# Stores moved in among the operand loads, four chunks and the last stretch before the layers: a float32 kernel bound by TensorE

## The chip, the cores and the metric

The kernel runs as one program on one core of a Trainium2 chip. The metric is the device time of one execution in microseconds (us). A core has five engines that run side by side and meet at semaphores: TensorE (PE in the profile, with its weight loads as PEld), VectorE (DVE), ScalarE (ACT), GpSimd (POOL) and SyncE (SP). Here SP issues every DMA, in one queue, in the order of its program; 16 DMA engines carry them out.

## The reference

Four sequences of 512 rows with 512 features go through one attention block with two feed-forward networks, and then through three layers with expert weights. All is float32. Cut to what matters:

```
attn     = softmax(q @ k.T * scale) @ v ; attn_out = attn @ Wp + bp
cms_out  = gelu(attn_out @ cW1 + cb1) @ cW2 + cb2 + one_hot(code)     # 512 -> 2048 -> 512
modifier = gelu(concat(attn_out, cms_out) @ mW1 + mb1) @ mW2 + mb2    # 1024 -> 2048 -> 512
y0       = clip(x + cms_out + modifier, 0, 1)
three times: h = gelu(y @ W_down[e] + b_down[e]) @ W_up[e] + b_up[e]  # 512 -> 256 -> 512
             y = layernorm(y + h) * gamma[e] + beta[e]
```

## The kernel before

Every float32 product is made of three matmuls of fp32r parts: each operand is split into a high part (rounded by ScalarE) and a low part (what VectorE finds is left), and `mm3` (line 739) multiplies high by high, high by low and low by high.

After the attention block the two feed-forward networks run over two pairs of sequences. Each pair has eight chunks; chunks 0 to 7 belong to the first pair (sequences 0 and 1), chunks 8 to 15 to the second. The first network (cW) takes chunks 0 to 3 and 8 to 11, the second (mW) chunks 4 to 7 and 12 to 15. The up part of a chunk uses Strassen's scheme with seven products in place of eight: a product is six matmuls of 128x512 on one weight operand of 256 KB, `ring[n % 6]`. The products are numbered through the whole program: 14 in the up part of chunks 8 to 11, 28 in chunks 12 to 15. The up part is followed by a down part: in chunks 0 to 11 eight steps of 12 matmuls (`down_chunk`), in chunks 12 to 15 another 14 products (`down_products`).

The weight operands of chunks 0 to 7 are made by ScalarE and VectorE and stored in DRAM (`up_operands`); from chunk 8 on SP loads them back into the ring of six. `load_operand(r)` (line 528) waits until product r - 6 has been used, and product r waits for the landing. So a load is issued five products before its product starts. In chunks 8 to 11 ScalarE and VectorE make the operands of the down products of chunks 12 to 15 in twelve buffers `stage`, and SP stores them (`store_operand`, line 519, 14 of them in each chunk).

In the same four chunks SP also moves: raw weights (`raw_piece`, 512 KB, shown as `rawp`, and `down_weights`, 256 KB, shown as `wraw`), and the first pair's y0. For y0, x is loaded into `xs` in four pieces of 512 KB (`x_piece`), VectorE adds and clips it (`y0_add`, `y0_clip`), SP spills it in four pieces (`y0_piece`) and, split in high and low (`first_pair_y0_hi`, `first_pair_y0_lo`), in eight pieces more (`y0_split_piece`). In chunk 15 SP loads what the three layers need first: the split y0 (`split_rows`), the weights of unit 0 and 1 (`unit_down`, `unit_up`; a unit is one layer of one sequence), four bias rows `bup0`, and y0 itself (`res`).

What sets the order is the program of each engine as it is written out by hand: each engine runs its instructions in order, and where a wait is not met, all behind it waits too. In SP's program of a chunk (lines 615 to 643) the 14 loads of the up part come one after another, and the stores of the chunk's operands 5 to 13 and the y0 pieces come after the last load, when TensorE is in the down part and takes nothing from the ring.

## Time and profile before

| | |
|---|---|
| median of 3 runs | 1187.41 us (1186.87 to 1187.45) |
| profiled execution | 1187.45 us, of which the span is 1185.6 us |
| PE busy | 1168.5 us of the span (99%), 5280 matmuls |
| DVE, ACT, POOL busy | 65%, 45%, 14% |
| DMA | 250.73 MB, mean 211 GB/s |
| granted TensorE clock | 0.998 |

The span runs from the first to the last instruction; the 1.85 us between it and the execution's own time lie around it. TensorE is the engine that sets the end: the chain of work that ended last consists of PE for 91%. So a change can gain only what PE stands idle, and costs what idle time it adds to PE.

### The profile page before, as it was taken

The numbers are of one execution on the slowest core, as the hardware profiler recorded it, in microseconds if no ns is written. First come the engines' busy times: TensorE is split into PE (matmuls) and PEld (weight loads), VectorE is DVE, ScalarE is ACT, GpSimd is POOL, SyncE is SP. The second block draws the span as 40 slices with busy tenths as digits, with TensorE's granted clock in tenths as the row PEclk, the third lists the DMA queues.
The fourth block names the chain that finished last, engine by engine and source line by source line (L and its number), as shares of the span: only waits on it lengthen the run. The fifth ranks groups of instructions, "written<-read, shape, count | busy, mean of one in ns | idle before, by whom it ended". The sixth has DMA issues, their size and how long they took to land.

```text
span 1185.6 us, 15568 instructions
## 1 busy us (share of the span) xinstructions
PE 1168.5 (99%) x5280; PEld 965.8 (81%) x5280; DVE 765.2 (65%) x1351; ACT 532.2 (45%) x964; POOL 162.6 (14%) x146
## 2 busy tenths in 40 slices
PE   9999999999999999999999999999999999999997
PEld 7888888888888788888888888888888887788886
DVE  6345386766677866656667577676464636777885
ACT  5434354563544534243435534533131313357886
POOL 1332230000000000000000000000000000349981
PEclk9999999999999999999999999999999999999999
DMA  5764453446554727272799688747767779937644
GB/s 206 271 217 162 167 186 126 160 142 223 214 177 159 269 98 255 99 252 97 260 386 335 223 289 298 245 155 192 229 195 229 195 193 316 321 137 223 220 161 177
DMA packets 113014, 250.73 MB, mean 211 GB/s; under 512 B 13333, under 2 KB 13333, under 8 KB 109607
## 3 DMA queue, kind: packets, MB, share of 16 engines
q1 hardware_dynamic: 112934, 249.73, 62.5%
q8 instruction: 43, 0.70, 0.2%
q14 instruction: 37, 0.30, 0.1%
HBM read 154.25 MB, written 95.43 MB: 211 GB/s over the span
## 4 chain that ended last, share of the span: by engine, by line
PE 91%; DVE 5%; DMA 2%; ACT 1%; issue 1%; POOL 0%; POOLq 0%; SPq 0%; DVEq 0%; ACTq 0%
PE psum L742 87%; PE psum L1002 2%; DMA ring<-down_operands 1%; DVE c_op L1595 1%; PE psum L793 1%; PE psum L776 1%; DMA res<-y_spill 1%; DVE a_op L1408 1%; DMA prep<-wdu_dram 0%; PE psum L789 0%; DVE res L1687 0%; DVE sm L1823 0%; DMA wqk_raw<-wqk_dram 0%; DVE ring L1485 0%; DVE z L1817 0%
## 5 line engine op out<-in xcount | busy, mean ns | idle before, releaser
L742 PE MATMUL psum<-a_op,ring 128*128 128x512 f32 x1344 | 316.5, 389 | 0.3 <-DVE w_t L1527 0.3
L742 PEld LDWEIGHTS psum<-a_op,ring 128*128 128x128 f32 x1344 | 252.2, 188 | 53.1 <-DVE w_t L1527 0.8
L742 PE MATMUL psum<-g_hl,w_hl 128*128 128x512 f32 x1152 | 263.6, 389 | 0.4 <-DVE w_hl L1546 0.4
L742 PEld LDWEIGHTS psum<-g_hl,w_hl 128*128 128x128 f32 x1152 | 216.1, 188 | 46.0 <-DVE w_hl L1546 0.8
L742 PE MATMUL psum<-c_op,ring 128*128 128x512 f32 x672 | 163.3, 390 | 0.4 <-DVE c_op L1595 0.2
L742 PEld LDWEIGHTS psum<-c_op,ring 128*128 128x128 f32 x672 | 125.9, 188 | 27.8 <-DVE c_op L1595 1.8
L1157 ACT ACTIVATE g<-g,sm 128x512 f32<-128x512 f32 x96 | 69.5, 724 | 137.4 <-DVE g L1533 67.1
L1553 DVE TENSOR_TENSOR g_hl<-g,g_hl 128x512 fp32r<-128x512 f32 x96 | 66.2, 689 | 51.5 <-ACT g_hl L1180 50.6
L1137 ACT CAST ring<-asum 128x256 fp32r<-128x256 f32 x96 | 38.5, 404 | 104.1 <-PE psum L742 76.1
L1180 ACT CAST g_hl<-g 128x512 fp32r<-128x512 f32 x96 | 58.6, 618 | 52.9 <-PE psum L742 52.9
L1898 POOL MEMSET acc_u<- 128x1024 f32 x1 | 1.0, 954 | 592.5 <-DVE w_hl L1546 592.5
L742 PE MATMUL psum<-dg,ring 128*128 128x512 f32 x336 | 77.4, 390 | 2.3 <-DMA ring<-down_operands 2.3
L742 PEld LDWEIGHTS psum<-dg,ring 128*128 128x128 f32 x336 | 62.9, 188 | 16.2 <-DMA ring<-down_operands 3.1
L742 PE MATMUL psum<-wu,h_hl 128*128 128x512 f32 x288 | 68.4, 393 | 0.0
L742 PE MATMUL psum<-yT,wd 128*128 128x512 f32 x288 | 67.9, 391 | 0.0
L1892 POOL TENSOR_TENSOR prep<-prep 128x512 f32<-128x512 f32 x36 | 50.2, 1401 | 128.5 <-ACT prep L1042 128.5
L742 PEld LDWEIGHTS psum<-yT,wd 128*128 128x128 f32 x288 | 53.7, 188 | 11.4 <-DMA wd<-wdu_split 0.4
L742 PEld LDWEIGHTS psum<-wu,h_hl 128*128 128x128 f32 x288 | 53.3, 188 | 10.7
L1566 DVE TENSOR_TENSOR res<-psum,res 128x512 f32<-128x512 f32 x72 | 48.6, 690 | 17.0 <-PE psum L742 17.0
L1164 ACT COPY u_t<-psum 128x512 f32<-128x512 f32 x32 | 18.7, 585 | 89.6 <-PE psum L742 89.6
L1485 DVE TENSOR_TENSOR ring<-asum,ring 128x256 fp32r<-128x256 f32 x96 | 40.2, 421 | 26.4 <-ACT ring L1137 25.9
L1521 DVE TENSOR_TENSOR v_t<-psum,u_t 128x512 f32<-128x512 f32 x32 | 22.1, 691 | 50.5 <-PE psum L742 50.4
(149 smaller groups left out, 1596.0 us busy)
## 6 DMA issues: line engine op xcount, KB each, us to landing
up_operands<-ring SPq DMA_DIRECT2D x168, 256.0 KB, 2.7
ring<-up_operands SPq DMA_DIRECT2D x168, 256.0 KB, 3.0
wdu_split<-prep SPq DMA_DIRECT2D x36, 512.0 KB, 2.9
down_operands<-stage SPq DMA_DIRECT2D x56, 256.0 KB, 4.3
ring<-down_operands SPq DMA_DIRECT2D x56, 256.0 KB, 2.9
rawp<-up_w_dram SPq DMA_DIRECT2D x24, 512.0 KB, 4.6
wraw<-dn_w_dram SPq DMA_DIRECT2D x48, 256.0 KB, 3.6
wd<-wdu_split SPq DMA_DIRECT2D x12, 1024.0 KB, 8.9
```

The lines of the kernel that those rows point to most:

```text
L742: ins = nc.tensor.matmul(ps, lw(el), rw(er), start=first and i == 0, stop=last and i == 2, skip_group_check=skip)
L776: ins = nc.tensor.transpose(bank[HIGH + d][:, i * P:(i + 1) * P], probs[:, i, d * P:(d + 1) * P], ident[:, :])
L1002: ins = nc.tensor.transpose(tr_bank(u, d)[:, i * P:(i + 1) * P], z[u % 3][:, i, d * P:(d + 1) * P], ident[:, :])
L1137: nc.scalar.copy(aop_dst(n)[:, 0, :], aop_src(n)).then_inc(aop_hi, 1)
L1157: nc.scalar.activation(dst, src, ACT.Gelu, bias=(cb1, mb1)[l][:, t:t + 1]).then_inc(gelu_done, 1)
L1164: nc.scalar.copy(u_t[:, :], bank[4 * q + BANK_OF[P1]]).then_inc(u_done, 1)
L1180: nc.scalar.copy(g_hl[t % GHL][:, 0, :], g[:, q, 2 * row + seq, :]).then_inc(g_hi_done, 1)
L1485: nc.vector.tensor_tensor(aop_dst(n)[:, 1, :], aop_src(n), f(aop_dst(n)[:, 0, :]), ALU.subtract).then_inc(aop_lo, 1)
L1521: nc.vector.tensor_tensor(v_t[:, :], bank[4 * q + BANK_OF[P6]], u_t[:, :], ALU.add).then_inc(comb, 1)
L1553: nc.vector.tensor_tensor(g_hl[t % GHL][:, 1, :], g[:, q, 2 * row + seq, :], f(g_hl[t % GHL][:, 0, :]), ALU.subtract).then_inc(g_lo_done, 1)
L1566: nc.vector.tensor_tensor(dst, bank[4 * seq + m], dst, ALU.add).then_inc(d_evac, 1)
L1892: nc.gpsimd.tensor_tensor(prep[i][:, 1, :], prep[i][:, 1, :], prep[i][:, 0, :], ALU.subtract).then_inc(p_lo, 1)
```

## The change

It changes no matmul and no arithmetic. In chunks 8 to 11 SP stores operand k + 3 right behind the load of step k (k from 2 to 10), the first two `down_weights` of a chunk come at steps 1 and 3, and the pieces of x and y0 come at steps 2, 4, 6 and 8 of the up part: x in chunk 8, the spill in chunk 9, the split pieces in chunks 10 and 11. `y0_add` and `y0_clip` take one each of the eight down steps of chunk 8; the splitting of y0 comes one chunk earlier, through one buffer `y0_hl` for high and low. In chunk 15 the split y0 is loaded in two transfers for each sequence (1024 KB each, before four of 512 KB), the up weights of unit 0 are loaded there too, the four bias rows come together at step 18, and the last part of the split y0 of sequence 1 is now ahead of `res`.

```diff
             def y0_split_piece(k):
-                b, h, e = k // 4, k // 2 % 2, k % 2
-                part = slice(2 * h, 2 * h + 2)
+                b, e, h = k // 4, k // 2 % 2, k % 2
                 sp.wait_ge(y0_lo_done, 2 * b + h + 1)
-                sp.dma_start(y0_split[b, :, e, part, :], xs[:, b, part, :] if e else f(y0_h[:, b, part, :])).then_inc(s_y0split, 16)
+                sp.dma_start(y0_split[b, :, e, 2 * h:2 * h + 2, :], f(y0_hl[:, e, 2 * h:2 * h + 2, :])).then_inc(s_y0split, 16)
...
-            down_weights(4 * NCHUNK)
-            down_weights(4 * NCHUNK + 1)
             for ci in range(NCHUNK, CS):
                 first, ops = aop_at(ci, 0), QC * PROD
                 for k in range(ops):
                     load_operand(first + RING + k)
-                    if AHEAD <= k + 3 < ops:
+                    if k in (1, 3):
+                        down_weights(4 * ci + k // 2)
+                    if k + 3 >= AHEAD:
+                        store_operand(first + 3 + k)
                         pieces_after(first + 3 + k)
-                    if ci == NCHUNK and k in (6, 11):
-                        x_piece(k // 11)
-                    if k == ops - 4:
+                    if k + 3 == ops - 1:
                         down_weights(4 * ci + 2)
+                        break
+                    if ci == NCHUNK and k in (2, 4, 6, 8):
+                        x_piece(k // 2 - 1)
+                    if ci == NCHUNK + 1 and k in (2, 4, 6, 8):
+                        y0_piece(k // 2 - 1)
+                    if ci in (NCHUNK + 2, NCHUNK + 3) and k in (2, 4, 6, 8):
+                        y0_split_piece(4 * (ci - NCHUNK - 2) + k // 2 - 1)
+                for k in range(ops - 3, ops):
+                    load_operand(first + RING + k)
                 down_weights(4 * ci + 3)
-                if ci == NCHUNK:
-                    for k in (2, 3):
-                        x_piece(k)
-                for k in range(AHEAD, ops):
-                    store_operand(first + k)
-                if ci == NCHUNK + 3:
-                    for k in range(4, 8):
-                        y0_split_piece(k)
-                    continue
-                for k in range(AHEAD):
-                    store_operand(first + ops + k)
-                    pieces_after(first + ops + k)
-                    if ci == NCHUNK + 1 and k > 0:
-                        y0_piece(k - 1)
-                    if ci == NCHUNK + 2 and k > 0:
-                        y0_split_piece(k - 1)
-                down_weights(4 * ci + 4)
-                down_weights(4 * ci + 5)
+                if ci + 1 < CS:
+                    for n in range(first + ops, first + ops + AHEAD):
+                        store_operand(n)
+                        pieces_after(n)
...
                 at_ = r - last_up - RING
-                if at_ in (3, 5, 7, 9):
-                    split_rows(0, at_ // 2 - 1)
-                if at_ == 11:
+                if at_ in (3, 6):
+                    split_rows(0, at_ // 3 - 1)
+                if at_ == 9:
                     unit_down(0)
-                if 14 <= at_ < 14 + B:
-                    b = at_ - 14
+                if at_ == 12:
+                    unit_up(0)
+                if at_ == 15:
+                    split_rows(1, 0)
+                if at_ == 18:
                     sp.wait_ge(aop_used, last_up + LAYER_STEPS[1].index((P7, 1)) + 1)
-                    sp.dma_start(bup0[:, b, :], bup_all[bass.ds(ex[b], 1)].to_broadcast([P, V])).then_inc(t_bup0, 16)
-                if at_ in (19, 21):
-                    split_rows(1, at_ // 2 - 9)
+                    for b in range(B):
+                        sp.dma_start(bup0[:, b, :], bup_all[bass.ds(ex[b], 1)].to_broadcast([P, V])).then_inc(t_bup0, 16)
+            split_rows(1, 1)
             sp.wait_ge(s_spill, 16 * 4)
             sp.wait_ge(aop_used, dop_at(NCH - 1, 9) + 1)
             sp.dma_start(res[:, 0, :, :], y0_dram[:, 0]).then_inc(s_y0in[0], 16)
-            for k in (2, 3):
-                split_rows(1, k)
+            unit_down(1)
             sp.wait_ge(aop_used, dop_at(NCH - 1, 11) + 1)
             sp.wait_ge(f_done, 3)
             sp.dma_start(res[:, 1, :, :], y0_dram[:, 1]).then_inc(s_y0in[1], 16)
-            unit_down(1)
-            unit_up(0)
             unit_up(1)
...
             def first_pair_y0_hi(seq, h):
                 act.wait_ge(y0_done, 2 * seq + h + 1)
-                nc.scalar.copy(y0_h[:, seq, 2 * h:2 * h + 2, :], xs[:, seq, 2 * h:2 * h + 2, :]).then_inc(y0_hi_done, 1)
+                if seq:
+                    act.wait_ge(s_y0split, 16 * 4)
+                nc.scalar.copy(y0_hl[:, 0, 2 * h:2 * h + 2, :], xs[:, seq, 2 * h:2 * h + 2, :]).then_inc(y0_hi_done, 1)
...
-                    if ci in (NCHUNK + 2, NCHUNK + 3) and d < 2:
-                        first_pair_y0_hi(ci - NCHUNK - 2, d)
+                    if ci in (NCHUNK + 1, NCHUNK + 2) and d < 2:
+                        first_pair_y0_hi(ci - NCHUNK - 1, d)
...
-                dve.wait_ge(s_xs[2 * seq + h], 16)
+                dve.wait_ge(s_xs, 16 * 4)
...
-                    if ci == NCHUNK and d in Y0_ADD_AT:
-                        y0_add(*divmod(Y0_ADD_AT.index(d), 2))
-                    if ci == NCHUNK + 1 and d < 4:
-                        y0_clip(*divmod(d, 2))
-                    if ci in (NCHUNK + 2, NCHUNK + 3) and 1 <= d <= 2:
-                        first_pair_y0_lo(ci - NCHUNK - 2, d - 1)
+                    if ci == NCHUNK:
+                        (y0_add, y0_clip)[d // 4](d % 4 // 2, d % 2)
+                    if ci in (NCHUNK + 1, NCHUNK + 2) and 1 <= d <= 2:
+                        first_pair_y0_lo(ci - NCHUNK - 1, d - 1)
```

In SP's queue in the up part of chunk 9, before, from the second load on (`ring` the operand loads, `rawp` and `wraw` raw weights, the buffer's number at the end of its name):

```order
L537 DMA ring_106<-up_operands 128x512
L537 DMA ring_107<-up_operands 128x512
L517 DMA rawp_100<-dn_p_dram 128x1024
L537 DMA ring_108<-up_operands 128x512
L537 DMA ring_103<-up_operands 128x512
L537 DMA ring_104<-up_operands 128x512
L537 DMA ring_105<-up_operands 128x512
L537 DMA ring_106<-up_operands 128x512
```

The same place in the changed kernel, from the second load to the fifth (the stores go to `down_operands`, the spill of y0 to `y_spill`):

```order
L536 DMA ring_106<-up_operands 128x512
L542 DMA wraw_101<-dn_w_dram 128x512
L536 DMA ring_107<-up_operands 128x512
L525 DMA down_operands<-stage_116 128x512
L516 DMA rawp_100<-dn_p_dram 128x1024
L597 DMA y_spill<-xs 128x1024
L536 DMA ring_108<-up_operands 128x512
L542 DMA wraw_102<-dn_w_dram 128x512
L525 DMA down_operands<-stage_117 128x512
L536 DMA ring_103<-up_operands 128x512
L525 DMA down_operands<-stage_118 128x512
L597 DMA y_spill<-xs 128x1024
```

Between the loads that came one after another stand now a store each, a piece of y0 behind every second, and two raw weights.

SP's queue at the end of chunk 15, before, from the second load behind the last bias row (`yT` the split y0, `res` y0 itself, `wd` the down weights of a unit):

```order
L537 DMA ring_108<-down_operands 128x512
L650 DMA yT_134<-y_split 128x1024
L537 DMA ring_103<-down_operands 128x512
L537 DMA ring_104<-down_operands 128x512
L650 DMA yT_134<-y_split 128x1024
L707 DMA res<-y_spill 128x2048
L650 DMA yT_134<-y_split 128x1024 x2
L712 DMA res<-y_spill 128x2048
```

And in the changed kernel, from the last of the four bias rows:

```order
L695 DMA bup_139<-bup_dram 128x512
L536 DMA ring_108<-down_operands 128x512
L536 DMA ring_103<-down_operands 128x512
L536 DMA ring_104<-down_operands 128x512
L639 DMA yT_134<-y_split 128x2048
L699 DMA res<-y_spill 128x2048
L648 ISA
L648 DMA wd_138<-wdu_split 128x4x512
L703 DMA res<-y_spill 128x2048
```

All of the second sequence's split y0 is now ahead of the first `res`, half of it was behind.

## Rows read from the trace of the kernel before

**Rows 1.** From the page: busy time of the engines, us (share of the span) and instructions

```profile
PE 1168.5 (99%) x5280; PEld 965.8 (81%) x5280; DVE 765.2 (65%) x1351; ACT 532.2 (45%) x964; POOL 162.6 (14%) x146
```

**Rows 2.** Waits of PE over the whole span: us in total, times, longest

```profile
PE psum L742 <- DMA ring<-down_operands: 2.3, 2, 1.5
...
PE psum L946 <- DMA res<-y_spill: 1.5, 1, 1.5
```

**Rows 3.** Timeline of PE, chunks 8 to 10: start, us, what

```profile
618.27 19.20 PE L742 MATMUL psum<-a_op,ring 128*128 128x512 f32 x84
...
659.07 19.20 PE L742 MATMUL psum<-a_op,ring 128*128 128x512 f32 x84
678.11 21.92 PE L742 MATMUL psum<-g_hl,w_hl 128*128 128x512 f32 x96
699.87 19.20 PE L742 MATMUL psum<-a_op,ring 128*128 128x512 f32 x84
```

**Rows 4.** Timeline of SP's DMA queue, chunks 8 and 9

```profile
660.63 3.04 SPq L537 DMA_DIRECT2D ring<-up_operands  x3
...
664.71 8.48 SPq L537 DMA_DIRECT2D ring<-up_operands  x7
...
679.15 7.83 SPq L526 DMA_DIRECT2D down_operands<-stage  x11
```

**Rows 5.** DMA issues of the page: count, KB each, median us to landing

```profile
ring<-up_operands SPq DMA_DIRECT2D x168, 256.0 KB, 3.0
```

**Rows 6.** Windows, all engines; the last two numbers are the DMA share and GB/s

```profile
600.00:610.00 10.00, 10.00 (x46) 8.29 (x45) 6.08 (x12) 4.34 (x10) 0.00 (x0) 1.00 1.03 409
630.00:640.00 10.00, 10.00 (x45) 8.29 (x45) 6.50 (x11) 5.16 (x10) 0.00 (x0) 1.00 0.94 325
640.00:650.00 10.00, 10.00 (x45) 8.26 (x44) 8.26 (x15) 5.84 (x12) 0.00 (x0) 1.00 1.03 384
860.00:870.00 10.00, 10.00 (x46) 8.29 (x45) 5.67 (x9) 2.15 (x4) 0.00 (x0) 1.00 0.68 189
980.00:985.00 5.00, 5.00 (x23) 4.13 (x22) 3.21 (x6) 1.02 (x2) 0.00 (x0) 1.00 0.96 328
1005.00:1010.00 5.00, 4.10 (x18) 3.38 (x19) 5.00 (x8) 0.00 (x0) 0.00 (x0) 1.00 1.03 384
```

**Rows 7.** Timeline of PE around the end of chunk 15; in brackets the idle time before

```profile
997.27 7.10 PE L742 MATMUL psum<-dg,ring 128*128 128x512 f32 x30 [0.76 <-DMA ring<-down_operands]
...
1005.90 7.13 PE L742 MATMUL psum<-dg,ring 128*128 128x512 f32 x30 [1.52 <-DMA ring<-down_operands]
1014.54 1.97 PE L946 MATMUL psum<-ident,res 128*128 128x128 f32 x16 [1.52 <-DMA res<-y_spill]
...
1029.04 5.61 PE L742 MATMUL psum<-wu,h_hl 128*128 128x512 f32 x24
```

**Rows 8.** The chain that ended last, same stretch: start, us, what

```profile
996.54 9.31 DMA ring<-down_operands
...
1007.65 6.84 DMA res<-y_spill
```

**Rows 9.** Timeline of SP's DMA queue in chunk 15

```profile
977.92 0.38 SPq L650 DMA_DIRECT2D yT<-y_split  x1
...
1014.30 2.60 SPq L666 DMA_DIRECT2D wu<-wdu_split  x2
```

**Rows 10.** Timeline of DVE, up part of chunk 8

```profile
628.94 0.42 DVE L1485 TENSOR_TENSOR stage<-asum,stage 128x256 fp32r<-128x256 f32 x1
```

**Rows 11.** Instructions on the tile xs: ns min/median/max, first and last start

```profile
L1602 DVE TENSOR_TENSOR xs<-res,xs x4: 1219/1219/1220, 645.2 to 653.6; 128x1024 f32<-128x1024 f32 x4
L1607 DVE TENSOR_SCALAR xs<-xs x4: 685/686/687, 682.2 to 688.7; 128x1024 f32<-128x1024 f32 x4
...
L1242 ACT CAST y_h<-xs x4: 1031/1046/1049, 722.5 to 764.5; 128x1024 fp32r<-128x1024 f32 x4
L1614 DVE TENSOR_TENSOR xs<-xs,y_h x4: 1218/1218/1222, 726.0 to 767.6; 128x1024 f32<-128x1024 f32 x4
```

More of the change, by code:

```diff
@@ L192, in build @@
         x_late = at("x_late", 112, [P, DT, S])
-        y0_h = at("y0_h", 72, [P, 2, DT, S], F32R)
+        y0_hl = at("y0_hl", 72, [P, 2, DT, S], F32R)
         yT = [at(f"yT{b}", 16 * b, [P, 2, DT, S], F32R) for b in range(B)]
@@ L327, in build @@
         d_evac = sem("down_bank_added")
-        s_xs = [sem(f"x_of_first_pair_landed_{i}") for i in range(4)]
+        s_xs = sem("x_of_first_pair_landed")
         s_xlate = sem("x_of_second_pair_landed")
@@ L449, in build @@
         DOWN = QC
-        Y0_ADD_AT = 2, 3, 5, 6
         SECOND_PAIR_SUM = {(0, 5): P7, (1, 5): P5, (DOWN, 1): P6, (DOWN, 4): P4}
@@ L592, in x_piece @@
                     sp.wait_ge(aop_used, used_after(NCHUNK - 1, 1, P6))
-                sp.dma_start(xs[:, k // 2, k % 2 * 2:k % 2 * 2 + 2, :], xin[k // 2, :, k % 2 * 2:k % 2 * 2 + 2, :]).then_inc(s_xs[k], 16)
+                sp.dma_start(xs[:, k // 2, k % 2 * 2:k % 2 * 2 + 2, :], xin[k // 2, :, k % 2 * 2:k % 2 * 2 + 2, :]).then_inc(s_xs, 16)
             def y0_piece(k):
@@ L642, in _ @@
-                down_weights(4 * ci + 4)
-                down_weights(4 * ci + 5)
-            def split_rows(b, k):
-                e, part = k // 2, slice(k % 2 * 2, k % 2 * 2 + 2)
+                        break
[5 more added lines that the diff above has]
+                        y0_split_piece(4 * (ci - NCHUNK - 2) + k // 2 - 1)
@@ L648, in split_rows @@
+                for k in range(ops - 3, ops):
+                    load_operand(first + RING + k)
+                down_weights(4 * ci + 3)
+                if ci + 1 < CS:
+                    for n in range(first + ops, first + ops + AHEAD):
+                        store_operand(n)
+                        pieces_after(n)
+            def split_rows(b, e):
                 sp.wait_ge(aop_used, aop_at(NCH - 1, 1) + LAYER_STEPS[1].index((P5, 0)) + 1)
                 sp.wait_ge(s_y0split, 16 * 8)
-                sp.dma_start(f(yT[b][:, e, part, :]), y0_split[b, :, e, part, :]).then_inc(s_yTin[b], 16)
+                sp.dma_start(f(yT[b][:, e, :, :]), y0_split[b, :, e]).then_inc(s_yTin[b], 16)
@@ L961, in t_down_mm @@
                         if m == 0 and u < 2:
-                            pe.wait_ge(s_yTin[u], 64)
+                            pe.wait_ge(s_yTin[u], 32)
                         elif m == 0 and u < B:
@@ L1611, in first_pair_y0_lo @@
                 dve.wait_ge(y0_hi_done, 2 * seq + h + 1)
-                dve.wait_ge(s_spill, 16 * 2 * (seq + 1))
-                part = xs[:, seq, 2 * h:2 * h + 2, :]
-                nc.vector.tensor_tensor(part, part, f(y0_h[:, seq, 2 * h:2 * h + 2, :]), ALU.subtract).then_inc(y0_lo_done, 1)
+                hl = y0_hl[:, :, 2 * h:2 * h + 2, :]
+                nc.vector.tensor_tensor(hl[:, 1, :, :], xs[:, seq, 2 * h:2 * h + 2, :], f(hl[:, 0, :, :]), ALU.subtract).then_inc(y0_lo_done, 1)
             def g_sum(ci, q, k):
```

## The prediction, made blind

> **What bounds the kernel now.** I read the page's busy times first: PE is busy 1168.5 us of 1185.6 [rows 1]. Next the waits of PE: of all its idle time, transfers account for 2.3 us on the ring and 1.5 us on `res` [rows 2], both in chunk 15 [rows 7]. Next PE's timeline of chunks 8 to 11, where most of the change lies: 84 matmuls of an up part follow 96 of a down part with no bracket of idle time, 19.04 us from the start of one to the start of the other [rows 3]. So in these four chunks the change can win nothing; it can only bring PE to wait. The question is what reserve the ring has. 14 products in 19.04 us are 1.36 us for one. The load of step k goes out about 0.2 us after the end of product k (the up part starts at 659.07, product 0 ends at 660.43, the first load is issued at 660.63 [rows 3, 4]) and its operand is wanted at the start of product k + 6, so 6.6 us after the issue. It lands after 3.0 us in the median [rows 5]. The reserve is 3.6 us of queueing in front of a load. Last come the windows, for what the 16 DMA engines can do: with a DMA share of about 1 they moved 409 and 384 GB/s where large transfers or stores stand alone, and 325 and 328 GB/s where ring loads are mixed in with other reads [rows 6].
>
> **The price of a transfer.** It is 262,144 bytes for 256 KB. At 325 GB/s this is 0.81 us, and I charge 0.8 us for a read of 256 KB (ring load or `wraw`) and 1.6 us for one of 512 KB (`rawp`, a piece of x). Bounds: at 409 GB/s it is 0.64 us; and in a window with nothing but ring loads (one for each 1.36 us, so 7.35 of them) the share was 0.68, which is 6.8 us / 7.35 = 0.93 us for one [rows 6]. I take 0.8 because the window it comes from has the mixture that the changed chunks will have. A store I charge at 0.65 us for 256 KB and 1.3 us for 512 KB, near the rate of 384 to 409 GB/s that the stretch of stores shows.
>
> **Chunks 8 to 11, up part.** Only the loads of steps 0 to 7 matter: the operands of steps 8 to 13 belong to the next up part, and the whole down part of 21.76 us lies between [rows 3]. In the order before, seven loads and one `rawp` are ahead of the load of step 7, spread over its 11 us, and nothing piles up. In the new order, counted from the load of step 1 (issued at 2 x 1.36 + 0.2 = 2.92 us after the start of the part) up to the load of step 7, these stand ahead: six ring loads (4.8 us), two `wraw` (1.6), five stores (3.25), one `rawp` (1.6), three y0 pieces (3.9 as stores). That is 15.15 us of work, and from the third load on the engines don't run dry. The load of step 7 then lands at 2.92 + 15.15 + 3.0 = 21.1 us; product 13 would start at 13 x 1.36 = 17.7 us. PE loses 3.4 us. Some of it is lost on products 10 to 12 already; what counts is the last. This holds for chunks 9 and 10. In chunk 8 the pieces are reads (4.8 for 3.9 us): 4.3 us. In chunk 11 there is no `rawp`: 1.8 us. Sum 4.3 + 3.4 + 3.4 + 1.8 = 12.9 us.
>
> With 0.64 us for each 256 KB in every direction, the queue is empty at the load of step 2 (4.28 us) and 12.16 us of work stand from there to step 7: 4.28 + 12.16 + 3.0 = 19.4, so 1.8 us late, 0.5 us in chunk 11; together 5.9 us. With 0.93 to 0.94 us for a read it is 4.8 us in chunks 9 and 10, 6.5 in chunk 8, 2.9 in chunk 11; together 19.0 us. None of this can be a gain, since PE has no gap there.
>
> The stores themselves wait for VectorE. Its last `stage` operand of chunk 8 was started at 628.94 us [rows 10], while the store of it now stands behind the load of step 10, which can't go out before 618.27 + 11 x 1.36 = 633.2 us [rows 3]; I cost this wait at nothing, with 4 us of cover. SP's issue itself is held up when the queue is full (11 stores took it 7.83 us, 0.71 each, where a load takes 0.3 [rows 4]); this only moves the waiting from the engines to SP and leaves the order, so it isn't counted twice.
>
> **VectorE and ScalarE.** The four additions (1.22 us each) move from down steps 2, 3, 5, 6 of chunk 8 to steps 0 to 3, and the four clips (0.69 us) into steps 4 to 7 [rows 11]. A down step of PE is 21.76 / 8 = 2.72 us. From 640 to 650 us VectorE was busy 8.26 us with two of the additions in it [rows 6, 11], so its own work is 5.8 us in 10, or 1.6 us in a step; with an addition it is 2.8 us for 2.72. It falls behind by less than 1 us over the four steps, and it makes the down operands up to two steps (5.4 us) ahead. Cost nothing; if the cover were gone, about 1 us once. The high and low parts of y0 (1.05 and 1.22 us) move one chunk earlier to like places: nothing.
>
> **Chunk 15.** Here the DMA engines have been near full from 977.92 us on [rows 6, 9], a load took 9.31 us to land, and the chain goes from it to `res` (issued 1007.65, landed 1014.49) and on to PE [rows 7, 8]. So what counts is how many bytes stand ahead of `res`. From step 3 on, before: four halves of the split y0 of sequence 0 (2 MB), `wd` (1), four bias rows (1), two halves of sequence 1 (1), 18 ring loads (4.5). Now: the split y0 of sequence 0 (2), `wd` (1), `wu` (1), all of sequence 1 (2), bias rows (1), the same ring loads. It is 2 MB more (2.10 million bytes): 5.1 us at 409 GB/s, 6.4 us at 328, and I take 5.8 us. The ring waits inside the chunk (the bias rows now stand four in a row ahead of the load of step 19) end before `res` does, so they are in this number and not on top. What it takes away later is the load of `wu`, wanted at 1029.04 us, 0 us of idle there [rows 7]: no gain.
>
> **Sum.** 12.9 + 5.8 = 18.7 us on the profiled execution's 1187.45 us, which is also the median of the runs within 0.04 us: 1206 us. Low end 5.9 + 5.1 = 11.0: 1198 us; high end 19.0 + 6.4 = 25.4: 1213 us.
>
> On the price of a transfer the Trainium skill has a rule that speaks against so large a loss: DMA: Bandwidth & Descriptors, section Anatomy of one DMA, gives 2.0 us and then bytes at 436 GB/s. For a ring load this would be 2.6 us to landing, where this trace has a median of 3.0. As an estimate from that page a 256 KB transfer takes 0.6 us, the chunks lose about 0.6 us each and the last stretch 4.8 us, some 1194 us in all.
>
> **The rivals.**
> *The engines are quicker than the windows say, and chunks 8 to 11 hide it all.* For it: with nearly only ring loads the share is 0.68 at 189 GB/s, so a share near 1 may not mean full, and stores and reads may overlap. Against it: in chunk 15 loads did take up to 9.31 us while the rate in the same chunk was 328 GB/s at 980 us [rows 6, 8]. Then only chunk 15 is left: 1187.45 + 5.8 = 1193 us. It decides for this if ring loads in chunks 9 to 11 land within 6.6 us.
> *It takes more than I charge.* Reads and writes that alternate could cost each other; with 1 us for each read the chunks lose more than the upper bound: 1213 to 1222 us. Against it: the stretch with stores and reads of x ran at 384 GB/s.
> *Faster.* The waits in chunk 15 come from small transfers and their order; if the three transfers of 1024 KB go through more quickly than halves and nothing else is late, PE's 2.3 us on the ring and 1.5 us on `res` vanish: 1183.6 us. It would need every ring load of chunk 15 to land within 6.6 us, with 2 MB more ahead of `res`. The rows speak against it.
> *No change that shows.* All waits of the new order fall into reserves that I don't see, and `res` was not late for its bytes: 1187 us.
>
> **Chances.** Forecast (1198 to 1213) 62 in 100; chunks hide it, with all between 1190 and 1198, 20; more than 1213 8; between 1190 and no change 1; no change 5; faster 4. The range 1192 to 1213 leaves out about 18 in 100. About 0.2% (2.4 us) is what a measurement can tell from no change: faster 0.04, same 0.06, slower 0.90.
>
> **What would show it.** In chunks 8 to 11: brackets of idle time in PE's timeline put down to the ring's `up_operands`, on the last four products of the up part, 3 to 4 us in a chunk and least in chunk 11, none in the down parts; landings of ring loads over 6.6 us; a DMA share near 1 over the whole up part and low in the down part. In chunk 15: `res` lands 5 to 6 us later after its chunk's start than before, and the ring waits are longest behind the four bias rows. The forecast is wrong if PE's up parts stay at 19.04 us, or if the idle time is put down to VectorE or ScalarE.

## The result, and the profile after

The changed kernel takes 1207.62 us (median of 4 runs, 1205.18 to 1208.35), beside 1187.18 us for the kernel before (1186.87 to 1187.45). It is slower by a factor of 1.0169, 95% interval 1.0151 to 1.0186, so by some 20 us. The forecast was 1206 us. The profiled execution took 1204.43 us with a span of 1202.7 us; it lies 3 us under its median, since these runs differ more among each other than those of the kernel before. Its granted clock is 0.996 in the mean (0.998 before).

The busy times on the page of the changed kernel, and the waits of PE, which answer to [rows 1, 2]:

```profile
PE 1172.8 (98%) x5280; PEld 964.8 (80%) x5280; DVE 763.3 (63%) x1351; ACT 533.2 (44%) x964; POOL 161.2 (13%) x146
```

The waits of PE (us in total, times, longest):

```profile
PE psum L731 <- DMA ring<-up_operands: 12.6, 14, 1.5
PE psum L731 <- DMA ring<-down_operands: 4.0, 3, 3.2
PE psum L935 <- DMA res<-y_spill: 1.1, 1, 1.1
```

The first wait row is new: 14 waits of at most 1.5 us for the loads of the up parts. The work of the engines is what it was. Next PE's timeline over the up part of chunk 9 and the start of its down part, which answers to the second and third of [rows 3] (start, us, what, in brackets the idle time before and its releaser):

```profile
661.38 12.40 PE L731 MATMUL psum<-a_op,ring 128*128 128x512 f32 x54
675.26 1.61 PE L731 MATMUL psum<-a_op,ring 128*128 128x512 f32 x6 [1.48 <-DMA ring<-up_operands]
677.26 1.63 PE L731 MATMUL psum<-a_op,ring 128*128 128x512 f32 x6 [0.38 <-DMA ring<-up_operands]
679.74 2.98 PE L731 MATMUL psum<-a_op,ring 128*128 128x512 f32 x12 [0.85 <-DMA ring<-up_operands]
683.60 1.63 PE L731 MATMUL psum<-a_op,ring 128*128 128x512 f32 x6 [0.88 <-DMA ring<-up_operands]
685.07 21.93 PE L731 MATMUL psum<-g_hl,w_hl 128*128 128x512 f32 x96
```

Nine products of six matmuls run through; from the tenth on PE waits four times. The up part takes 685.07 - 661.38 = 23.69 us where it took 19.04. A break costs more than its bracket: six matmuls behind a wait take 1.61 to 1.63 us, where one of 14 products in a row takes 1.36, so 14 breaks and the 12.6 us of the wait row are together some 16 us. By the same starts chunk 8 takes 23.54, chunk 10 23.46 and chunk 11 21.84 us; together the four up parts are 16.4 us longer. The down parts keep their 21.76 us.

SP's DMA queue in that chunk, three neighbours, and the landing time of the ring loads issued from 661 to 684 us, which answer to [rows 4, 5]:

```profile
667.93 1.07 SPq L542 DMA_DIRECT2D wraw<-dn_w_dram  x1
669.05 1.56 SPq L525 DMA_DIRECT2D down_operands<-stage  x1
670.71 0.88 SPq L536 DMA_DIRECT2D ring<-up_operands  x1
```

The landing of the ring loads issued from 661 to 684 us:

```profile
DMA to landing us min/median/max: 2.5/6.8/7.6
```

A load is late in two ways. It lands 6.8 us after its issue in the median, and it is issued late: the load at 670.71 is that of step 4, which was due at 661.38 + 5 x 1.36 + 0.2 = 668.4. The raw weight and the store ahead of it held SP for 1.07 and 1.56 us, where the first loads and stores of this up part took 0.3 to 0.4 each. The load of step 7 goes out 4.1 us late (676.58 for 672.46).

The windows, with the DMA share and the GB/s last, which answer to [rows 6]: the whole down part of chunk 8 and a piece near its end, then five stretches of the up part of chunk 9:

```profile
639.62:661.38 21.76, 21.76 (x97) 18.02 (x96) 15.83 (x26) 11.25 (x21) 0.00 (x0) 1.00 0.52 201
655.00:660.00 5.00, 5.00 (x23) 4.13 (x22) 1.63 (x3) 3.12 (x5) 0.00 (x0) 1.00 0.00 1
...
664.30:667.00 2.70, 2.70 (x13) 2.24 (x12) 2.60 (x6) 1.02 (x3) 0.00 (x0) 1.00 0.76 250
667.00:670.00 3.00, 3.00 (x15) 2.46 (x15) 1.71 (x5) 1.59 (x3) 0.00 (x0) 1.00 0.89 259
670.00:675.00 5.00, 3.78 (x17) 2.81 (x15) 3.21 (x7) 3.87 (x8) 0.00 (x0) 1.00 0.97 365
675.00:680.00 5.00, 3.50 (x13) 2.39 (x14) 2.50 (x5) 0.49 (x2) 0.00 (x0) 1.00 1.04 410
680.00:685.00 5.00, 4.12 (x18) 3.09 (x18) 1.57 (x3) 2.68 (x5) 0.00 (x0) 1.00 1.04 409
```

The down part has 201 GB/s as a whole (324 in the kernel before, from 637.31 to 659.07) and 1 GB/s near its end; the second half of the up part has 410. The change has moved work out of a stretch that had room for it.

Last the end of chunk 15, PE's timeline, two issues of SP's queue and two pieces of the chain that ended last; [rows 7 to 9] answer:

```profile
1017.95 4.37 PE L731 MATMUL psum<-dg,ring 128*128 128x512 f32 x18 [0.16 <-issue]
1025.57 5.98 PE L731 MATMUL psum<-dg,ring 128*128 128x512 f32 x18 [3.25 <-DMA ring<-down_operands]
1032.61 1.97 PE L935 MATMUL psum<-ident,res 128*128 128x128 f32 x16 [1.06 <-DMA res<-y_spill]
```

SP's DMA queue there:

```profile
1013.80 2.29 SPq L695 DMA_DIRECT2D bup<-bup_dram  x4
1016.19 1.96 SPq L536 DMA_DIRECT2D ring<-down_operands  x3
```

The chain that ended last:

```profile
1017.95 3.02 PE psum L731 x12
...
1021.04 11.53 DMA res<-y_spill
```

`res` takes 11.53 us to land where it took 6.84. While it is under way PE waits 3.25 us for a load issued behind the four bias rows, and the 18 matmuls behind that wait take 5.98 us where the 18 ahead of it take 4.37. But the chain goes from PE's matmuls at 1017.95 to the issue of `res` and straight to its landing: the wait for the ring lies beside it, and PE is through with it and still waits 1.06 us for `res`. The windows there:

```profile
1020.00:1023.00 3.00, 2.32 (x11) 1.58 (x9) 3.00 (x5) 0.00 (x0) 0.00 (x0) 1.00 0.87 139
1026.00:1029.00 3.00, 3.00 (x9) 2.34 (x8) 0.88 (x2) 0.00 (x0) 0.00 (x0) 0.51 1.01 420
```

In the first, `res` has just been issued and the engines are 0.87 busy and move 139 GB/s; in the second PE is busy all the time, but at a granted clock of 0.51, its lower level of 1.2 GHz, which it fell to behind the long wait.

### The profile page after: what moved, and what is told of

The parts are those of the page before. It is cut to its first block, busy times and chain, and to the rows that moved or that the text cites. A ratio compares the mean times of both kernels' runs of the same rounds, so it can differ in the third digit from the quotient of the medians.

```text
span 1202.7 us, 15558 instructions
## 1 busy us (share of the span) xinstructions
PE 1172.8 (98%) x5280; PEld 964.8 (80%) x5280; DVE 763.3 (63%) x1351; ACT 533.2 (44%) x964; POOL 161.2 (13%) x146
## 4 chain that ended last, share of the span: by engine, by line
PE 87%; DMA 5%; DVE 4%; ACT 1%; issue 1%; SPq 1%; POOL 0%; POOLq 0%; DVEq 0%; ACTq 0%
PE psum L731 84%; DMA ring<-up_operands 3%; PE psum L991 2%; DMA res<-y_spill 1%; DMA ring<-down_operands 1%; PE psum L782 1%; DVE c_op L1586 1%; PE psum L765 1%; DVE a_op L1399 1%; DMA prep<-wdu_dram 0%; DVE res L1676 0%; DVE sm L1810 0%; PE psum L778 0%; DVE ring L1476 0%; DVE z L1804 0%
## 5 line engine op out<-in xcount | busy, mean ns | idle before, releaser
L731 PE MATMUL psum<-a_op,ring 128*128 128x512 f32 x1344 | 320.3, 390 | 12.9 <-DMA ring<-up_operands 12.6
L731 PEld LDWEIGHTS psum<-a_op,ring 128*128 128x128 f32 x1344 | 251.0, 188 | 70.7 <-issue 16.4
L1153 ACT COPY u_t<-psum 128x512 f32<-128x512 f32 x32 | 18.7, 585 | 89.7 <-PE psum L731 89.6
```

The lines of the kernel that those rows point to most:

```text
L731: ins = nc.tensor.matmul(ps, lw(el), rw(er), start=first and i == 0, stop=last and i == 2, skip_group_check=skip)
L1153: nc.scalar.copy(u_t[:, :], bank[4 * q + BANK_OF[P1]]).then_inc(u_done, 1)
```

## The experiments

Each run had runs of the kernel before beside it (medians 1185.53 to 1186.51 us), and the ratios are to them.

**The two halves by themselves.** `chunks_only` has the new order in chunks 8 to 11 and the old one in chunk 15, `tail_only` the reverse. The edit in short, the first against the changed kernel, the second against the kernel before:

```diff
# chunks_only: in chunk 15 the lines of the kernel before
-                if at_ in (3, 6):
-                    split_rows(0, at_ // 3 - 1)
+                if at_ in (3, 5, 7, 9):
+                    split_rows(0, at_ // 2 - 1)
...
# tail_only: in chunk 15 the lines of the changed kernel
+                if at_ == 12:
+                    unit_up(0)
```

> The change in chunks 8 to 11 alone, with chunk 15 as before. In the trace of the changed kernel the four up parts are longer by 4.5, 4.7, 4.4 and 2.8 us. Theory (the loads stand behind more bytes in one queue): 16 to 17 us over the kernel before, so 1203.5 to 1204.5 us, and the rest of the change's cost comes from chunk 15. Rival (a good part of the cost comes from chunk 15, or from the two together, as the median of the changed kernel is 3 us above its profiled execution): under 1200 us.

> The change in chunk 15 alone. By the bytes ahead of the first load of y0 (2 MB more) 5.8 us: 1193 us. By the trace of the changed kernel, where the stretch from chunk 12 to the first transposes of y0 is 3.9 us longer and the rest of the layers 1 us shorter: 1190 to 1191 us. The sum of this and of the chunks alone should be the whole change, 20.4 us; if it is more than 2 us off, the two parts act on each other.

Measured, `chunks_only`: 1203.03 us beside 1185.65, ratio 1.0141 (1.0124 to 1.0158), so +16.7 us. `tail_only`: 1192.82 us, ratio 1.0050 (1.0033 to 1.0066), +5.9 us. Together 22.6 where the whole showed 20.1. That is more than the 2 us named above, but within the intervals, each some 2 us wide to either side; that the two parts act on each other isn't shown. Most of the loss is in the chunks. In `tail_only` PE's timeline, before the wait for `res`, has the same picture as the whole, and `res` takes as long to land:

```profile
1013.90 5.98 PE L741 MATMUL psum<-dg,ring 128*128 128x512 f32 x18 [3.79 <-DMA ring<-down_operands]
1020.23 1.97 PE L945 MATMUL psum<-ident,res 128*128 128x128 f32 x16 [0.35 <-DMA res<-y_spill]
```

The chain that ended last, again past the wait for the ring:

```profile
1008.83 11.36 DMA res<-y_spill
```

**Stores or pieces?** `stores_in_up` is the kernel before with the stores between the loads and nothing else; `pieces_in_up` is `chunks_only` with the stores back in the down part.

```diff
# stores_in_up
                     if AHEAD <= k + 3 < ops:
+                        store_operand(first + 3 + k)
                         pieces_after(first + 3 + k)
...
-                for k in range(AHEAD, ops):
-                    store_operand(first + k)
# pieces_in_up
                     if k + 3 >= AHEAD:
-                        store_operand(first + 3 + k)
                         pieces_after(first + 3 + k)
...
+                for k in range(AHEAD, ops):
+                    store_operand(first + k)
```

> The kernel before with one edit: the nine stores of a chunk stand between the loads (behind the loads of steps 2 to 10); raw down weights, x and y0 pieces stay where they were. Theory (bytes ahead of the load of step 7, at the prices of the prediction): 4.28 + 8.85 + 3.0 = 16.1 us against 17.7 us when product 13 starts, in spite of nine stores more: no loss, 1187 us, at most 1 us. Rival 1 (what costs is the alternation of reads and writes, or SP's program held up behind each store): the loss is there with the stores alone, 2 us and more in each chunk, 1195 us or more. Rival 2 (the load waits for VectorE's low part through the store ahead of it): likewise, with PE's waits in the trace put down to the ring but the ring loads landing in 3 us.

> The change in chunks 8 to 11 without the stores: these come behind the last load as before, while the pieces of x and y0 and two raw weights stand between the loads as in the changed kernel; chunk 15 as before. Theory: 2.92 + 11.9 + 3.0 = 17.8 us for the load of step 7 in chunks 9 and 10, about 1 us more in chunk 8, nothing in chunk 11: 1 to 2 us in all, 1188 to 1189.5 us. So neither half costs much alone and the two together cost 16 us, since it is the reserve of the ring that is used up first. Rival (each transfer between the loads has a price of its own): 8 us or more, half of the whole.

Measured, `stores_in_up`: ratio 1.0007 (0.9997 to 1.0016), nothing, with one PE wait of 0.95 us, in chunk 8. `pieces_in_up`: ratio 1.0048 (1.0032 to 1.0063), +5.7 us, more than the 1 to 2 that were expected; its up parts take 20.69, 20.71, 20.17 and 19.04 us. So the forecast of no loss for the stores held, and for the pieces the result lies between the theory (1 to 2 us) and the rival (8 or more). Neither group alone makes the 16.4 us; it is their sum in one stretch that passes the reserve. In chunk 9 of `pieces_in_up` stands a window behind the first piece of y0 and a raw piece (issued at 663.50 and 663.07):

```profile
664.50:667.50 3.00, 3.00 (x15) 2.49 (x14) 1.71 (x5) 1.62 (x4) 0.00 (x0) 1.00 0.81 128
```

For three microseconds engines that are 0.81 busy move 128 GB/s. Against 410 GB/s that is some 2 us of work left undone, and this up part is 1.7 us longer where 0.1 was expected, so the dip is large enough to be what my 1 to 2 us lacked. What makes it isn't shown.

**Order or fullness?** In `side_queue` GpSimd's own queue issues the stores and the pieces of x and y0, and SP's queue keeps the loads and raw weights. If a load is late because it stands in line behind them in SP's queue, it is in time now; if the 16 engines are full, it isn't.

```diff
# side_queue, against chunks_only
-                        store_operand(first + 3 + k)
...
+            def side_store(n):
+                pool.wait_ge(aop_lo, n + 1)
+                nc.gpsimd.dma_start(down_ops[n - LOADED], f(aop_dst(n)[:, :, :].rearrange("p e n -> p (e n)"))).then_inc(s_dst[n % STG], 16)
```

> The changed order of chunks 8 to 11 (with chunk 15 as before), but the stores and the pieces of x and y0 are issued by GpSimd, on its own queue, at the same steps (each waits for the same product); SP keeps the ring loads and the raw weights. The bytes in the up part are those of the chunks alone (1203.0 us, 17.4 over before). Theory (a ring load is late because it stands behind these bytes in SP's one queue): the loads now go out on time and share the engines with the other queue; even at half the rate a load lands in about 4 to 5 us, under 6.4: nearly nothing is lost, 1186 to 1189 us. Rival (the 16 engines are full in the up part, and it doesn't matter whose queue a transfer is in): the loss stays, 1200 us or more.

Measured: 1204.39 us beside 1185.53, ratio 1.0150 (1.0129 to 1.0172), no gain on `chunks_only`, and the theory that it is the order in SP's queue falls. SP issues its loads on time now (six of them, steps 4 to 9, without a break from 669.94 us on), and they land later. Landing of the ring loads issued from 655 to 685 us (in `chunks_only` 6.5 us in the median):

```profile
DMA to landing us min/median/max: 2.8/10.5/13.2
```

The windows there (DMA share and GB/s last):

```profile
676.00:680.00 4.00, 1.61 (x6) 1.05 (x6) 2.06 (x4) 0.78 (x2) 1.26 (x3) 1.00 1.04 415
682.00:687.00 5.00, 4.21 (x11) 3.05 (x10) 1.29 (x2) 1.57 (x3) 0.54 (x1) 0.50 1.04 414
```

PE's timeline, its longest wait in the chunk:

```profile
680.54 1.89 PE L723 MATMUL psum<-a_op,ring 128*128 128x512 f32 x6 [2.03 <-DMA ring<-up_operands]
```

A median of 10.5 us to landing at 415 GB/s: the engines have more to do than they can. The Trainium skill states in DMA: Bandwidth & Descriptors, section Issuing engines are not separate DMA queues, that transfers issued by SP, ScalarE or GpSimd run on the same 16 engines and interleave. This run agrees: with two queues the rate is 415 GB/s, with one 410. No run used ScalarE's queue for the second.

**Take work out of the stretch.** `rawp_behind` puts the raw piece of 512 KB behind the last load of its chunk, `wraw_ahead` puts the two raw weights of 256 KB, now at steps 1 and 3, back into the down part before. Both are otherwise `chunks_only`.

```diff
# rawp_behind
                         store_operand(first + 3 + k)
-                        pieces_after(first + 3 + k)
...
+                pieces_after(first + ops - 1)
# wraw_ahead
-                    if k in (1, 3):
-                        down_weights(4 * ci + k // 2)
...
+                    down_weights(4 * ci + 4)
+                    down_weights(4 * ci + 5)
```

> The chunks alone, with the raw pieces of 512 KB (one at step 2, one at step 9 of chunks 8 and 9, one in chunk 10) behind the last load of the up part. By the prediction's price (1.6 us for the one at step 2, in three chunks) 4.8 us less than the chunks alone: 1198 us. In the traces the rate of the engines falls under 250 GB/s for about 1.5 us shortly after this piece in each chunk while work is queued; if this belongs to the piece (rival), it is 3 us a chunk, 9 us in all: 1194 us. If the bytes of the piece were hidden, 1203 us as before.

> The chunks alone (1203.0 us), with the two raw down weights of steps 1 and 3 issued in the down part before, as in the kernel before. It takes two transfers of 256 KB out of what stands ahead of the load of step 7 in each of four chunks. By the prediction's price 0.8 us each, 6.4 us in all: 1196.6 us; at the full rate of 410 GB/s (0.64 us) 5.1 us: 1198 us. Rival (they come before the stores and find the engines empty, so they cost nothing): 1202 us or more.

Measured, `rawp_behind`: 1198.01 us, ratio 1.0096 (1.0077 to 1.0115), 5.0 us less than `chunks_only` (5.3 by the ratios), where 3 x 1.6 = 4.8 was charged. `wraw_ahead`: 1196.23 us, ratio 1.0083 (1.0067 to 1.0098), 6.8 us less, where 4 x 1.6 = 6.4 was charged (5.1 at the full rate). The rival that the dip belongs to the raw piece (9 us back) falls. In a full stretch each 256 KB of reads that is taken out gives back 0.83 and 0.85 us, stores left in place. The wait that stays in chunk 9 of `wraw_ahead` is one of the few:

```profile
681.15 1.63 PE L734 MATMUL psum<-a_op,ring 128*128 128x512 f32 x6 [2.19 <-DMA ring<-up_operands]
```

With these runs the up part of chunk 9 can be set against the pieces of 256 KB that stand ahead of the load of step 7, from the load of step 1 on:

| run | pieces ahead | up part, us |
|---|---|---|
| kernel before | 8 | 19.04 |
| `stores_in_up` | 13 | 19.26 |
| `pieces_in_up` | 16 | 20.71 |
| `rawp_behind` | 19 | 21.50 |
| `wraw_ahead` | 19 | 22.14 |
| `chunks_only` | 21 | 23.48 |

The loss follows the number of pieces first, about 0.55 us for each from 16 on; which ones they are makes 0.6 us between the two runs with 19.

**Chunk 15: bytes, or the place of the bias rows.** `tail_wu_back` takes 1 MB (the up weights of unit 0) out of chunk 15 again. `tail_bias_spread` keeps every byte of `tail_only` and only puts the four bias rows back to steps 14 to 17, one behind each load.

```diff
# tail_wu_back, against tail_only
-                if at_ == 12:
-                    unit_up(0)
...
+            unit_up(0)
# tail_bias_spread, against tail_only
-                if at_ == 18:
+                if 14 <= at_ < 14 + B:
...
-                    for b in range(B):
+                    for b in (at_ - 14,):
```

> The change in chunk 15 alone (1192.8 us, 5.9 to 7.2 over before), with the up weights of unit 0 (1 MB) back behind the rest. Theory (the bytes ahead of the first load of y0 set the end, 2.6 to 3.2 us for 1 MB): 1189.5 to 1190 us. Rival (the four bias rows in a row ahead of the load of step 19 set it, 3.8 us of wait in that trace, or the order of the last transfers): within 1 us of 1192.8 us.

> The change in chunk 15 alone (1192.8 us), with the four bias rows at steps 14 to 17 as before in place of all four at step 18. The bytes ahead of the first load of y0 are the same. In the trace with the four in a row the load of step 19 makes PE wait 3.8 us, and the granted clock then falls to 0.5 for about 3 us. Theory (the wait in one piece costs its clock too): the gap is cut into shorter ones, the clock stays, and 1.5 to 3 us come back, 1190 to 1191.5 us. Rival (only the bytes ahead of y0 count): 1192.8 us within 1 us.

Measured, `tail_wu_back`: 1190.47 us, ratio 1.0039 (1.0025 to 1.0052), 1.3 us less than `tail_only` by the ratios, between the theory and the rival. The wait for `res` is gone, yet the ring wait behind the bias rows is the longest of all, and the low clock follows it:

```profile
1010.36 6.61 PE L740 MATMUL psum<-dg,ring 128*128 128x512 f32 x18 [4.22 <-DMA ring<-down_operands]
```

Here, with 1 MB less ahead of `res`, the chain that ended last does go through the ring load:

```profile
1001.77 8.55 DMA ring<-down_operands
1010.32 0.04 issue
1010.36 6.61 PE psum L740 x18
```

The windows there (DMA share and GB/s last), first while the bias rows are under way (issued from 998.54 us on), then behind the wait:

```profile
1002.00:1007.00 5.00, 4.14 (x19) 3.10 (x17) 5.00 (x9) 0.62 (x1) 0.00 (x0) 1.00 1.02 159
1009.00:1015.00 6.00, 4.64 (x11) 3.71 (x12) 2.04 (x4) 0.00 (x0) 0.00 (x0) 0.50 1.01 420
```

`tail_bias_spread`: 1188.71 us beside 1186.51, ratio 1.0016 (1.0005 to 1.0027), so 4 us less than `tail_only` with the same bytes ahead of `res`:

```profile
1008.40 7.21 PE L741 MATMUL psum<-dg,ring 128*128 128x512 f32 x30 [0.74 <-DMA ring<-down_operands]
1017.29 1.97 PE L945 MATMUL psum<-ident,res 128*128 128x128 f32 x16 [1.68 <-DMA res<-y_spill]
```

The chain that ended last:

```profile
1010.14 7.11 DMA res<-y_spill
```

No ring wait over 1.6 us, the clock stays at 1.00, and `res` is waited for. It takes 7.11 us to land, where it took 11.36 in `tail_only`, 4.25 us less, and is issued 1.3 us later; the two profiled executions are 3.1 us apart, the medians 4.1. That is more than the 1.5 to 3 us expected, and it came another way: in `tail_only` the gap in PE and its low clock lay beside the landing of `res` and not on the chain. So of the 5.9 us about 1.9 are the 2 MB more and their order (1188.71 x (1 - 1/1.0016)) and 4 are the place of the four bias rows.

**Is there a gain in moving the bias rows out of the kernel before?** `bias_late` issues all four behind the first `res`; `bias_split` keeps two at steps 14 and 15, sends the other two behind the first two units' weights, and the scale and shift rows of units 0 and 1 later too.

```diff
# bias_late and bias_split, against the kernel before
-                if 14 <= at_ < 14 + B:
+                if 14 <= at_ < 16:          # bias_split; none in bias_late
...
+            for b in (2, 3):            # bias_split; range(B), at an earlier place, in bias_late
+                sp.dma_start(bup0[:, b, :], bup_all[bass.ds(ex[b], 1)].to_broadcast([P, V])).then_inc(t_bup0, 16)
...
+                if u == 2:                  # bias_split only
+                    unit_rows(0, 0, 0)
+                    unit_rows(1, 0, 1)
```

> The kernel before with one edit, meant to beat it: the four bias rows of chunk 15 (1 MB, wanted only when y0 stands transposed) go out behind the first load of y0 in place of at steps 14 to 17. Theory (bytes ahead of the ring load of step 17 and of y0): the wait of 1.5 us of product 23 goes, and y0 lands 2.6 to 4 us earlier, so its wait of 1.5 us goes too; the wait of 0.8 us behind the weights stays: 3 us less, about 1183 us, ratio 0.9975. Rival (the last products or the bias rows themselves are then late by as much): no change.

> A second try to beat the kernel before: of the four bias rows only the two for the first sequences stay in chunk 15 (steps 14 and 15); the other two go out when chunk 15 is done, and the scale and shift rows of units 0 and 1 go behind the down weights of unit 2. In the traces the engines fall to 120 to 270 GB/s while the bias rows (one DRAM row read to 128 partitions) are under way. Theory: half a MB of this slow kind less ahead of product 23 and of y0: its wait of 1.5 us goes, y0 lands 1.5 to 2 us earlier: 2 to 3 us less than the kernel before, ratio 0.998. Rival (the slow transfers hurt as much where they are now): no change or slower.

Measured, `bias_late`: 1188.70 us beside 1185.53, ratio 1.0017 (1.0007 to 1.0027): slightly slower, and my theory falls. With 1 MB less ahead of it `res` still took 8.7 us to land, with the bias rows now in flight beside it, and PE waited longer than in the kernel before (1.52 in [rows 7]), then ran at the low clock:

```profile
1014.18 3.67 PE L945 MATMUL psum<-ident,res 128*128 128x128 f32 x16 [3.36 <-DMA res<-y_spill]
```

The windows there (DMA share and GB/s last):

```profile
1011.00:1015.00 4.00, 0.82 (x4) 0.82 (x5) 2.79 (x4) 0.00 (x0) 0.00 (x0) 0.72 0.72 174
1013.00:1019.00 6.00, 4.82 (x20) 4.53 (x21) 1.30 (x3) 0.00 (x0) 0.00 (x0) 0.50 0.91 277
```

Again a low rate, 174 GB/s, where bias rows are under way. `bias_split`: 1183.99 us beside 1186.51, ratio 0.9980 (0.9969 to 0.9992). It beats both kernels, by 2.5 us against the one before: a small gain, as expected, whose interval just leaves out no change. The two edits of this run aren't separated; by the starts in PE's timelines 1.7 of the 2.0 us between the two profiled executions are there at the transposes of `res`, ahead of the scale and shift rows. Of the two ring waits of [rows 7] one is gone and one is short, and the wait for `res` is left:

```profile
997.08 13.94 PE L747 MATMUL psum<-dg,ring 128*128 128x512 f32 x60 [0.33 <-DMA ring<-down_operands]
1012.86 1.97 PE L951 MATMUL psum<-ident,res 128*128 128x128 f32 x16 [1.84 <-DMA res<-y_spill]
```

## Why the prediction was right, and where it was not

**What bounds the kernel.** Right. PE had no gap in chunks 8 to 11, nothing could be won there, and all that came was new waits of PE on the ring.

**The price of 256 KB, 0.8 us.** Right as an average, for reads. Taking out 512 KB in three chunks gave back 5.0 us (4.8 charged), and 512 KB in four gave 6.8 (6.4 charged).

**Chunks 8 to 11.** The mechanism was right, its term too small: 12.9 us predicted, 16.4 measured (4.3, 3.4, 3.4, 1.8 against 4.5, 4.65, 4.4, 2.8). The failing step is the term of 15.15 us of work: it lets the engines work at a steady price from 2.92 us on. It can be followed in chunk 9. Ahead of the load of step 7 stand 21 pieces of 256 KB (six loads, two `wraw`, five stores, `rawp` as two, three y0 pieces as six), 5.5 MB, for which the sum had 15.15 us, a mean of 363 GB/s. The windows above give, from 664.3 us on, 250 GB/s for 2.7 us, 259 for 3, 365 for 5 and 410 after: 5.5 MB take 16.1 us, a mean of 341. Then 664.3 + 16.1 + 3.0 for the landing = 683.4, where product 13 starts at 683.60. The rates are read from the stretch itself, so this says where the time is and doesn't prove the sum's form. The price was too high for the second half of the stretch and too low for the first 5.7 us, and the first half won. The breaks of PE (0.25 us each) are not on top of this, as the last product waits for its load in any case; they only eat into the idle time ahead of it.

The slow first half has two parts. In its first 2.7 us the engines simply weren't full: their share is 0.76, and the kernel before has 182 GB/s at the same place of its up part. Behind that, 6.5 to 9.5 us from the start of chunk 9, the rate goes with what stands there. The changed kernel has 299 GB/s; `wraw_ahead`, which lacks the two raw weights at steps 1 and 3 but has `rawp`, stores and pieces, has 399; `rawp_behind`, which has them and lacks `rawp`, has 335:

```profile
667.88:670.88 3.00, 3.00 (x15) 2.48 (x14) 1.59 (x4) 1.94 (x4) 0.00 (x0) 1.00 0.98 299
667.00:670.00 3.00, 3.00 (x15) 2.46 (x14) 1.57 (x4) 1.94 (x4) 0.00 (x0) 1.00 1.04 399
668.50:671.50 3.00, 3.00 (x15) 2.45 (x15) 1.57 (x4) 1.94 (x4) 0.00 (x0) 1.00 0.97 335
```

In chunks 8, 10 and 11 `wraw_ahead` is the quicker of the two at this place as well (359, 380 and 393 against 245, 333 and 307). Yet 256 KB gave back nearly as much in `rawp_behind` (0.83 us) as in `wraw_ahead` (0.85), in both cases more than the 0.64 us of the full rate, so the raw weights can't be named as the one cause. Why these reads slow the engines there is open; no run moved them to another place of the same stretch.

**SP's issue is held up and "this only moves the waiting".** Right, and `side_queue` shows it: with the issues in time the landing time rose from 6.5 us (`chunks_only`) to 10.5, and the loss stayed. So the sign "landings of ring loads over 6.6 us" was a weak one: the median of 6.8 barely passes it, though each of the last loads up to step 7 is also issued 3 to 4 us late.

**VectorE, ScalarE and the stores' waits, 0.** Right: no wait of PE in these chunks is put down to them, and moving the stores alone cost nothing that shows.

**Chunk 15.** The size was about right (5.8 us predicted, 5.9 in `tail_only`; 3.9 by the starts in the trace of the changed kernel), partly by luck. The step that failed is "what counts is how many bytes stand ahead of `res`": the same bytes cost 1.9 us with the bias rows one behind each load, and 5.9 with all four in a row, so 4 us belong to an order that the sum had at nothing.

Twice the mechanism was another than the one charged. First, the 2 MB more don't delay `res` itself: in `tail_bias_spread` it lands after 7.11 us, where the kernel before had 6.84 [rows 8]. They cost some ring waits ahead of its issue, and little, as the engines moved more than before over the same stretch. Here is the stretch from 977 us to the landing of `res`, first in the kernel before, then in `tail_bias_spread`:

```profile
977.00:1014.50 37.50, 33.74 (x147) 26.92 (x145) 26.79 (x40) 10.61 (x18) 0.00 (x0) 1.00 0.97 324
977.00:1017.25 40.25, 34.66 (x146) 26.59 (x145) 26.90 (x40) 10.70 (x18) 0.00 (x0) 1.00 1.00 364
```

The share near 1 in this stretch was read as near full, and there was room left. Second, with the four rows in a row, and the low rate when `res` is issued, its landing takes 11.36 to 11.53 us.

The step "the ring waits inside the chunk end before `res` does, so they are in this number and not on top" held: in the changed kernel and in `tail_only` the chain passes by the wait of 3.25 and 3.79 us. In `tail_wu_back`, with 1 MB less ahead of `res`, it doesn't, and the wait of 4.22 us with the low clock behind it sets the end. The forecast did name the place ("longest behind the four bias rows"), but gave it no price. Its sign "`res` lands 5 to 6 us later after its chunk's start" came out at 3.9, counted from chunk 12. Two errors of about 4 us with opposite signs made the right number.

**The whole, in the profiled execution.** 17.1 us longer by the starts in PE's timelines: the stretch ahead of chunk 8 is 2.2 us shorter (616.08 against 618.27), the four up parts 16.4 longer, the stretch from there to the transposes of `res` 3.9 longer, and the end after them 1.0 shorter. The first lies ahead of nearly all that the change moves. The end after the transposes differs as much among kernels that have the old order there (170.4 us in `side_queue`, 172.0 in `pieces_in_up`). What the change moves is thus 16.4 + 3.9 = 20.3 us, which agrees with the 20 us between the medians, where the forecast had 18.7.

**The rivals.** *Quicker engines* had the wrong outcome: 410 GB/s, at the lower bound of the price, came only in the second half of an up part. The prediction's estimate from the Trainium skill (DMA: Bandwidth & Descriptors, section Anatomy of one DMA), 1194 us, is 13 us short. That page's fit is for transfers issued by GpSimd. In this case chunk 9 has 341 GB/s over the stretch and 410 at best. *Takes more than charged* holds in part for the chunks (16.4, with a bound of 19.0). *Faster* found its mechanism in `bias_split`, by taking the bias rows apart and not by larger transfers.

## What to carry to other kernels

Before transfers are moved beside others, count the bytes in the stretch up to the last load that is needed, divide by the rate that the trace shows in a full stretch, and compare with the time until that load is wanted. Adding either half of the work here cost 0 and 6 us, and both together 17, while the engines had room in the down part behind. A second queue doesn't help when the engines are full. Small loads that are slow for their bytes, like a row read to all partitions, belong neither in a row ahead of a load that is needed soon (`tail_only`) nor beside one (`bias_late`). And before a long wait is given a price, look in the chain whether it lies on the path or beside it.

## What the runs showed of the hardware

- A read of one row of memory to all 128 partitions (the bias rows, 256 KB landed each) goes with a low rate of all transfers, and the low rate moves with them. Four of them in a row go with a window of 139 GB/s at a share of 0.87 in the changed kernel and 159 at 1.02 in `tail_wu_back`, four beside `res` with 174 GB/s at 0.72, and in the kernel before, one behind each load, the window is this one:

```profile
1000.00:1005.00 5.00, 4.37 (x20) 3.29 (x18) 5.00 (x10) 1.88 (x3) 0.00 (x0) 1.00 0.94 229
```

- A DMA share near 1 doesn't mean a full rate: 159 GB/s at 1.02 (`tail_wu_back`, with bias rows) and 410 GB/s at 1.04 (the changed kernel) were both measured.
- One wait of PE of 3.25 us or more (3.36, 3.79, 4.22) was each time followed by the granted clock's lower level, which cost 1.6 to 2.2 us on the next 16 or 18 matmuls. The waits of at most 1.5 us in the chunks of the changed kernel had no such effect. Around 2 us it went both ways: behind one wait of 2.11 us in chunk 8 of `chunks_only` the clock was 0.66 over the next 5 us and 24 matmuls took 7.50 us (5.60 in the kernel before), behind one of 2.19 us in `wraw_ahead` it stayed at 1.00. In `side_queue` it came behind waits of 1.56 and 2.03 us that followed closely.
